# Between two edge layers of a graph network: biases as a row of ones, scaling and products copied out by ScalarE, first picks made ahead

### What does this kernel compute?

```python
# message layer, h = relu(layernorm(x))
msg = relu(h[src] + edge_attr_96)
aggr = segment_sum(msg, dst)
m = relu((h + aggr) @ W1 + b1) @ W2 + b2
x = x + h + relu(m)
# between the layers
h = relu(layernorm(x))
# gate layer: both need edge_input = [h[src], edge_attr_32]
messages = gelu(edge_input @ mW1 + mb1) @ mW2 + mb2
gates = sigmoid(gelu(edge_input @ gW1 + gb1) @ gW2 + gb2)
```

### What does the change do?

- `b2` becomes a 97th row of `w2` and the gate layer's first biases a 97th row of `wh`; the left operands get a row of ones. VectorE's addition of `b2` is folded into the pass that takes the maximum; the second bias becomes a plain copy, by ScalarE.
- The scaling by the inverse root, with the maximum, goes to ScalarE, one instruction for each tile, and ScalarE writes the first float16 part of h beside it. VectorE takes the mean in one pass fewer, and makes the second float16 part after the last group.
- The 25 picks of the gate layer's first pair of groups are made by VectorE ahead of the last two additions of the message layer; the split of the gate bias follows them. The memsets of `ones` and `bias` move to the start of the message layer.

```diff
+def center_rows(nc, link, x, d, square, s):
+    total, var = s[:, 0, :], s[:, 1, :]
+    link(nc.vector.reduce_sum(total, x, AX))
+    link(nc.vector.scalar_tensor_tensor(out=d, in0=spread(total, D), scalar=-1.0 / D, in1=x,
+                                        op0=ALU.mult, op1=ALU.add))
+    link(nc.vector.tensor_tensor(square, d, d, ALU.mult))
+    link(nc.vector.reduce_sum(var, square, AX))
+    link(nc.vector.tensor_scalar(var, var, 1.0 / D, EPS, ALU.mult, ALU.add))
...
@@ message_layer, gpsimd
+            nc.gpsimd.memset(pre.ones[:, :], 1.0)
+            nc.gpsimd.memset(pre.bias[:, :, :], 0.0).then_inc(made, 1)
...
+            pool.wait_ge(gathered, PICKED * (NG // 2))
+            nc.gpsimd.memset(hT[D:D + 1, :], 1.0).then_inc(made, 1)
+            pool.wait_ge(made, 4)
             nc.gpsimd.memset(pre.aggT[:, :], 0.0).then_inc(pre.agg_cleared, 1)
@@ message_layer, scalar
+            for c in range(NG // 2, NG // 2 + 2):
+                act.wait_ge(row_loaded[c % 2], 16 * (c // 2 + 1))
+                nc.scalar.activation(pre.src_near[:, c - NG // 2, :], src_row[:, c % 2, 0:PAIR], ACT.Identity,
+                                     bias=middle[:, 0:1]).then_inc(widened, 1)
...
+            def scale_rows(q):
+                m0, n = GROUPS[q]
+                act.wait_ge(scales_ready, q + 1)
+                for i in range(m0, m0 + n):
+                    last = nc.scalar.activation(h[:, i, :], t[:, i, :], ACT.Relu, scale=s[:, 3, i:i + 1])
+                last.then_inc(normed, 1)
+                act.wait_ge(normed, q + 1)
+                nc.scalar.activation(parts[:, m0:m0 + n, 0:D], h[:, m0:m0 + n, :], ACT.Copy,
+                                     scale=ROW_LIFT).then_inc(rounded, 1)
+
+            def first_out(q):
+                n = GROUPS[q][1]
+                act.wait_ge(first_ready, q + 1)
+                if q >= 2:
+                    act.wait_ge(pre.first_stored[q % 2], 16 * (q // 2))
+                got = sums[0:NP, 0:2, :].rearrange("p b (a d) -> p (b a) d", d=256)
+                nc.scalar.activation(first[:, q % 2, 0:n, :], got[:, 0:n, 0:2 * D], ACT.Copy
+                                     ).then_inc(pre.first_out, 1)
...
-            for turn in range(last_q + 2):
+            for turn in range(last_q + 3):
                 if turn + 1 < last_q:
                     hide(turn + 1)
-                if turn >= 2:
+                if 2 <= turn < last_q + 2:
                     turn_out(turn - 2)
                 if turn < last_q:
                     root(turn)
+                    scale_rows(turn)
+                if turn >= 3:
+                    first_out(turn - 3)
@@ message_layer, vector
+            for j in range(NT):
+                nc.vector.tensor_scalar(pre.gate_pick[:, j, :], pre.src_near[:, 0, :], node_no[:, j:j + 1],
+                                        1.0 / ROW_LIFT, ALU.is_equal, ALU.mult)
             for i in range(LAG):
                 add_total((NG + i) % LAG, steps + (1 + i))
             dve.wait_ge(step_added, steps + (1 + LAG))
             dve.sem_inc(all_summed, 1)
+            (the split of the gate bias into three, as it stood in the gate layer)
...
+            for q, (m0, n) in enumerate(GROUPS):
+                v, to = h[:, m0:m0 + n, :], x[:, m0:m0 + n, :]
                 dve.wait_ge(mixed, q + 1)
+                mixes = sums[0:NP, 4 + q % 2, 0:n * 128].rearrange("p (n w) -> p n w", w=128)[:, :, 0:D]
+                nc.vector.scalar_tensor_tensor(out=v, in0=mixes, scalar=0.0, in1=v, op0=ALU.max,
+                                               op1=ALU.add).then_inc(mixed_out, 1)
                 dve.wait_ge(mixed_out, q + 1)
                 link(nc.vector.tensor_tensor(to, to, v, ALU.add))
+                of = s[:, :, m0:m0 + n]
+                center_rows(nc, link, to, t[:, m0:m0 + n, :], v, of)
+                inverse_root(nc, link, root_asked, root_done, dve, of[:, 1, :], of[:, 2, :], of[:, 3, :],
+                             of[:, 4, :], q + 1)
+                dve.sem_inc(scales_ready, 1)
+            dve.wait_ge(rounded, 1 + len(GROUPS))
+            nc.vector.scalar_tensor_tensor(out=parts[:, :, D:2 * D], in0=h[:, :, :], scalar=ROW_LIFT,
+                                           in1=parts[:, :, 0:D], op0=ALU.mult, op1=ALU.subtract).then_inc(split, 1)
@@ gated_layer, vector
-            make_picks(0, 0)
-            make_picks(0, 1)
-            dve.wait_ge(rounded, 1)
-            nc.vector.scalar_tensor_tensor(out=parts[:, :, D:2 * D], in0=h[:, :, :], scalar=ROW_LIFT,
-                                           in1=parts[:, :, 0:D], op0=ALU.mult, op1=ALU.subtract).then_inc(split, 1)
-            (the split of the gate bias into three)
+            dve.sem_inc(picked, NT)
```

More of the change, by code:

```diff
@@ L25 @@
 EPS = 1e-5
-LOADS = 25
+LOADS = 27
 FAR = 8192.0
@@ L825, in __init__ @@
         self.pick = space[0:NP, :].bitcast(F16).rearrange("p (s t e) -> p s t e", s=2, t=NT)
-        self.hT = space[0:D, 0:N]
+        self.hT = space[0:D + 1, 0:N]
         self.first = space[0:NP, 3136:3136 + 2 * 4 * 2 * D].rearrange("p (i n d) -> p i n d", i=2, n=4)
@@ L834, in __init__ @@
         self.w1 = m.sb("w1", [D + DE, 2 * D], F32)
-        self.wh = m.sb("wh", [D, 2 * D], F32)
+        self.wh = m.sb("wh", [D + 1, 2 * D], F32)
+        self.src_near = m.sb("src_near", [NP, 2, PAIR], F16)
+        self.ones = m.sb("ones", [128, 128], BF16)
+        self.bias = m.sb("bias", [128, 2, 2 * D], BF16)
         self.we = m.sb("we", [4 * DE, 2 * D], F32)
@@ L851, in __init__ @@
         row = lambda v, n: v.unsqueeze(0).to_broadcast([n, v.shape[0]])
-        self.loads = [(self.wh[:, 0:D], mw1[0:D, :]), (self.wh[:, D:2 * D], gw1[0:D, :]),
+        self.loads = [(self.wh[0:D, 0:D], mw1[0:D, :]), (self.wh[0:D, D:2 * D], gw1[0:D, :]),
+                      (self.wh[D:D + 1, 0:D], row(mb1, 1)), (self.wh[D:D + 1, D:2 * D], row(gb1, 1)),
                       (self.w1[:, 0:D], mw1), (self.w1[:, D:2 * D], gw1),
@@ L859, in __init__, with message_layer @@
                       (self.scale[:, :], row(ln_g, NP)), (self.shift[:, :], row(ln_b, NP))]
-def message_layer(nc, g, src_rows, dst, edges, w1, b1, w2, b2, pre):
+def message_layer(nc, g, src_rows, on_src, dst, edges, w1, b1, w2, b2, pre):
     with ExitStack() as ctx:
@@ L877, in message_layer @@
         w1_sb = m.sb("w1", [D, D], F32)
-        w2_sb = m.sb("w2", [D, D], F32)
+        w2_sb = m.sb("w2", [D + 1, D], F32)
         b1_sb = m.sb("b1", [D, 1], F32)
-        b2_sb = m.sb("b2", [NP, D], F32)
+        bias_part = m.sb("bias_part", [NP, 2, 2 * D], BF16)
+        bias_rest = m.sb("bias_rest", [NP, 2, 2 * D], F32)
         both = m.sb("both", [EP, 2 * 4 * NP], F32)
-        hid = both[0:D, :].rearrange("p (i w) -> p i w", i=2)
+        hid = both[0:D + 1, :].rearrange("p (i w) -> p i w", i=2)
         dst_i = both[:, 0:ET].bitcast(I32)
@@ L900, in message_layer @@
         first_ready = m.sem("first_ready")
-        root_asked = m.sem("root_asked"); root_done = m.sem("root_done")
+        root_asked = m.sem("root_asked"); root_done = m.sem("root_done"); scales_ready = m.sem("scales_ready")
         block = ctx.enter_context(nc.Block())
@@ L914, in _ @@
             sp.dma_start(w1_sb[:, :], w1).then_inc(loaded, 16)
-            sp.dma_start(w2_sb[:, :], w2).then_inc(loaded, 16)
+            sp.dma_start(w2_sb[0:D, :], w2).then_inc(loaded, 16)
             sp.dma_start(b1_sb[:, :], b1.unsqueeze(1)).then_inc(loaded, 16)
-            sp.dma_start(b2_sb[:, :], b2.unsqueeze(0).to_broadcast([NP, D])).then_inc(loaded, 16)
+            sp.dma_start(w2_sb[D:D + 1, :], b2.unsqueeze(0)).then_inc(loaded, 16)
             for group in range(NG):
@@ L935, in _ @@
                                      pre.gw1[D:D + DE, :]).then_inc(pre.loaded, 16)
+            for c in range(2):
+                sp.wait_ge(widened, NG // 2 - 1 + c)
+                sp.dma_start(src_row[:, (NG // 2 + c) % 2, 0:PAIR],
+                             on_src[c, :].unsqueeze(0).to_broadcast([NP, PAIR])
+                             ).then_inc(row_loaded[(NG // 2 + c) % 2], 16)
             tiles = pre.table.rearrange("(t p) d -> p t d", p=NP)
@@ L994, in hide @@
                     act.wait_ge(mixed, q - 1)
-                nc.scalar.activation(hid[:, q % 2, 0:n * NP], sums[0:D, 2 + q % 2, 0:n * NP], ACT.Relu,
+                nc.scalar.activation(hid[0:D, q % 2, 0:n * NP], sums[0:D, 2 + q % 2, 0:n * NP], ACT.Relu,
                                      bias=b1_sb[:, 0:1]).then_inc(hidden_out, 1)
@@ L1000, in turn_out @@
                 act.wait_ge(hT_ready, q + 1)
-                nc.scalar.activation(hT[:, m0 * NP:(m0 + n) * NP].rearrange("p (n w) -> p n w", w=NP),
+                nc.scalar.activation(hT[0:D, m0 * NP:(m0 + n) * NP].rearrange("p (n w) -> p n w", w=NP),
                                      sums[0:D, 6 + q % 2, 0:n * 128].rearrange("p (n w) -> p n w", w=128)[:, :, 0:NP],
@@ L1038, in _ @@
             dve.wait_ge(loaded, 80)
```

(57 more changed lines are left out.)

### What did one profiled run look like?

One profiled execution on the slowest core, in us unless ns is written; L12 is line 12 of the kernel. 1 busy time (PEld: TensorE's weight loads), 2 busy tenths in 40 slices (PEclk: granted clock), 3 DMA queues, 4 the chain that ended last, 5 costly groups with the idle time before them and its releaser, 6 DMA issues.

```text
span 3303.6 us, 73960 instructions
## 1 busy us (share of the span) xinstructions
PE 2807.4 (85%) x25677; PEld 2263.3 (69%) x25678; DVE 2368.9 (72%) x6272; ACT 768.1 (23%) x1414; POOL 1212.1 (37%) x1205
## 2 busy tenths in 40 slices
PE   3777777899999988998799999999598888988984
PEld 0211121699999987777699999998476777766763
DVE  6988777753333355325798888887699999999986
ACT  0123455520000005001111111111133333332321
POOL 0000000000000000000577777776177777777771
PEclk9999998889999997999899999999599999999896
DMA  0000000000000000000454444443233333433330
GB/s 29 0 0 0 0 0 0 2 2 2 2 2 2 1 1 5 1 1 10 99 132 117 119 115 117 120 119 77 57 104 103 105 105 106 107 104 101 105 97 22
DMA packets 108156, 180.81 MB, mean 55 GB/s; under 512 B 36346, under 2 KB 69900, under 8 KB 107867
## 3 DMA queue, kind: packets, MB, share of 16 engines
q0 software_dynamic: 47824, 89.19, 11.5%
q1 hardware_dynamic: 60043, 87.59, 9.3%
HBM read 171.88 MB, written 4.80 MB: 53 GB/s over the span
## 4 chain that ended last, share of the span: by engine, by line
POOL 32%; issue 10%; DVE 5%; PE 2%; DMA 1%; DVEq 0%; ACT 0%; POOLq 0%; ACTq 0%
POOL gate_rows L1327 20%; POOL msg_rows L956 13%; DVE pre_space L1030 2%; PE msg_sums L1152 1%; PE msg_sums L1167 0%; DMA first_rows<-pre_space 0%; DVE msg_rows L1054 0%; DVE pre_space L1450 0%; DMA msg_rows<-h_rows,all_src_i 0%; PE gate_sums L1581 0%; ACT msg_src_near L968 0%; DMA msg_src_row<-src_rows 0%; DVE pre_space L1122 0%; DVE msg_rows L1050 0%; DVE all_h L1518 0%
## 5 line engine op out<-in xcount | busy, mean ns | idle before, releaser
L1327 POOL DMA_INDIRECT gate_rows<-first_rows,all_src_i x637 | 655.1, 1028 | 198.3 <-issue 193.8
L956 POOL DMA_INDIRECT msg_rows<-h_rows,all_src_i x539 | 535.0, 993 | 164.1 <-issue 163.8
L943 POOL MEMSET pre_middle<- 125x1 f32 x1 | 0.1, 98 | 1590.8 <-POOLq L649 1590.8
L1152 PE MATMUL msg_sums<-pre_parts,pre_space 125*128 125x192 f16 x6125 | 530.7, 248 | 37.5 <-DVE pre_space L1030 37.3
L1152 PEld LDWEIGHTS msg_sums<-pre_parts,pre_space 125*128 125x128 f16 x6125 | 512.3, 99 | 44.3 <-DVE pre_space L1030 39.1
L579 PE MATMUL hop_sums<-dense_work,dense_counts 125*128 125x192 f16 x6250 | 520.7, 247 | 14.0 <-DVE dense_t L533 6.4
L579 PEld LDWEIGHTS hop_sums<-dense_work,dense_counts 125*128 125x128 f16 x6250 | 517.9, 98 | 16.6 <-DVE dense_t L533 6.9
L1556 PE MATMUL gate_sums<-pre_space,pre_parts 125*96 125x384 f16 x2450 | 459.7, 349 | 5.3 <-DVE pre_parts L1424 5.3
L422 PE MATMUL cnt_sums<-cnt_hot,cnt_near 128*128 x1000 | 347.9, 411 | 118.6 <-DVE cnt_hot L361 113.9
L1556 PEld LDWEIGHTS gate_sums<-pre_space,pre_parts 125*96 125x96 f16 x2450 | 315.3, 132 | 140.5 <-issue 30.8
L1030 DVE TENSOR_SCALAR pre_space<-msg_src_near,pre_node_no 125x640 f16<-125x640 f16 x1225 | 393.6, 395 | 11.6 <-ACT msg_src_near L968 11.3
(11 more groups left out here) (261 smaller groups left out, 3320.7 us busy)
## 6 DMA issues: line engine op xcount, KB each, us to landing
msg_edge<-edges SPq DMA_DIRECT2D x98, 384.0 KB
msg_src_row<-src_rows SPq DMA_DIRECT2D x49, 312.5 KB
gate_edge<-edges SPq DMA_DIRECT2D x98, 128.0 KB
gate_rows<-first_rows,all_src_i POOLq DMA_INDIRECT x637
gate_src_row<-on_src SPq DMA_DIRECT2D x49, 187.5 KB
msg_rows<-h_rows,all_src_i POOLq DMA_INDIRECT x539
gate_inputs<-on_edges SPq DMA_DIRECT2D x49, 48.0 KB, 1.9
first_rows<-pre_space SPq DMA_DIRECT2D x6, 375.0 KB
```

The lines of the kernel that those rows point to most:

```text
L956: nc.gpsimd.indirect_dma_start(out=rows[:, r, k, :], out_offset=None, in_=table, in_offset=bass.IndirectOffsetOnAxis(ap=src_i[:, at:at + 1 ...
L1152: last = nc.tensor.matmul(got[group % 2][:, n, 0:2 * D], pick[:, c % 2, j, i * EP:(i + 1) * EP], parts[:, j, :], start=(j == 0), stop=(j = ...
L1327: nc.gpsimd.indirect_dma_start(out=rows[:, r, k, :], out_offset=None, in_=table, in_offset=bass.IndirectOffsetOnAxis(ap=src_i[:, at:at + 1 ...
```

### How fast was the old version?

| what | value |
|---|---|
| profiled execution, its own time | 3305.37 us |
| its span | 3303.6 us |
| GpSimd, indirect DMA of the gate layer (L1327) | 637 instructions, 655.1 us busy |
| VectorE, last one-hot of the message layer (L1078) | begins at 2305.53 us |
| VectorE, one pass over four tiles, 125x384 f32 (L1106, L1109, L101, L107) | 0.554 to 0.558 us each |
| VectorE, second bias, 125x768 (L1122) | 0.958 us each |
| ScalarE, 96x500 out of PSUM (L1001, L995) | 0.573 and 0.662 us |
| TensorE, table product of one group (L1208), late groups | 2.89 us |
| last two stores of the table | 5.65 and 5.66 us |
| VectorE, split of h (L1424) | from 2386.79 us, 2.65 us |
| GpSimd, IOTA then first gather of the message layer | 2.80 us; gather at 1599.81 us |

### What did the forecast say?

The prediction took GpSimd's 637 gathers to bound the gate layer, so the kernel's end moves with the first gather. It summed -6 + 3.7 + 0.5 - 2.3 = -4 us to 3296.5 us, range 3288 to 3303.

### Faster or slower?

Run time stayed within half a per cent, down by 0.36%.

The changed kernel takes 3288.51 us, the median of 6 runs (3286.02 to 3290.39), against 3299.99 us before (6 runs); the ratio is 0.9964, with a 95% interval of 0.9951 to 0.9976. Timed again beside the kernel before, in more runs (7 against 12), the ratio was 0.9974 (0.9963 to 0.9985): 3290.39 against 3298.66 us.

A forecast was written before the change was run, and what follows sets the result against it.

The forecast's parts named there:

- the term won between the layers: From first mixed group to the gate layer's first gather: less VectorE work per group, 6 us taken as won.
- the low clock: Between the layers: TensorE's clock nearer 1.2 than 2.4 GHz, so its work makes over 7 us in the full turns.
- ScalarE's order: Between the layers: scaling, part and copy precede ScalarE's next hidden activation; the table's product waits for the previous group's copy.
- The picks ahead of the last additions: End of the message layer: 25 picks, 5.91 us, now ahead of the last additions; TensorE's start 3.7 us later.
- The memsets: Start of the message layer: memsets ahead of its gathers cost 0.5 us.
- The head of the gate layer: Gate layer's first gathers: the 2.89 us one beside the split of h should take 0.95, neighbours less; 2.3 us back.

### Why was the prediction right, and where not?

The prediction was 3296.5 us, within a range of 3288 to 3303, and took "within 0.2%" for the likeliest (0.61, against 0.31 for faster by more). The time was 3288.51 us, 0.36% less, 0.5 us inside the range; the second timing gave 0.26% less. The direction held; the size was short, and the outcome was not the one held likeliest. It added four terms: 6 us won between the layers, 3.7 us lost by the picks, 0.5 us by two memsets, 2.3 us won where the gate layer begins.

**The main cause is the term won between the layers.** VectorE does two passes of 0.56 us, a small one and the second bias less for each group, so the gate layer's first gather, which sets off the gathers that bound the rest of the kernel, comes sooner after the first group. Two traces of before show 63.42 and 63.34 us for that stretch, three of after 55.28, 55.83 and 54.91: 8.0 us less. With this work alone changed and the first picks left in the gate layer, it took 54.40 us and the kernel 0.9975 of before (0.9958 to 0.9993); with the moved picks and splits alone it took 64.24 us and the kernel 1.0004 (0.9995 to 1.0014). Both kernels have the two memsets early, too.

**That term was mis-sized: 6 us forecast, 8.0 us measured.** VectorE alone was put at 5.2 us a group and 12 us in all, of which 6 were to be left, since TensorE at the low clock and ScalarE's order would stretch the full turns (those with a table product) to over 7 us. Measured: 5.17 us a group for the first five, TensorE being about a group ahead there; only the sixth took 7.49 us. By stretch (us, busy time and count on TensorE, its weight loads, VectorE, ScalarE and GpSimd, granted clock, DMA share, GB/s) the traces show, in this order, the changed kernel up to its last group and from there to the gather; its second and its third trace up to the last group; and the kernel with one ScalarE copy moved ahead, both stretches:

```profile
2316.71:2350.05 33.34, 27.03 (x96) 21.15 (x94) 26.08 (x73) 15.66 (x43) 0.00 (x0) 0.56 0.08 24
2350.05:2371.99 21.94, 11.33 (x34) 8.90 (x34) 5.52 (x16) 7.55 (x18) 0.18 (x2) 0.57 0.33 98
2317.96:2351.30 33.34, 28.74 (x96) 22.15 (x94) 26.08 (x72) 15.55 (x43) 0.00 (x0) 0.50 0.08 22
2320.95:2353.24 32.29, 25.31 (x96) 19.67 (x94) 26.07 (x73) 15.55 (x43) 0.00 (x0) 0.61 0.08 21
2320.80:2351.82 31.02, 25.42 (x102) 19.87 (x101) 26.08 (x73) 16.25 (x44) 0.00 (x0) 0.61 0.10 29
2351.82:2369.30 17.48, 8.56 (x29) 6.10 (x28) 5.51 (x16) 6.60 (x17) 0.17 (x1) 0.60 0.38 114
```

Before, the last group began 42.20 us after the first and the gather 21.22 us later. So 8.9 us were won up to the last group (42.20 less 33.34) and 0.7 us lost behind it. The clock stayed near 1.2 GHz (0.56; before 0.58), as forecast.

**Part of VectorE's gain was given back by ScalarE's order and by the low clock, as forecast in kind.** The order: the copy of a table group stood behind the root and the scaling of a later group, and TensorE idled 2.41 us for it ahead of the second table product and 3.12 us ahead of the fourth. At the same mean clock up to the last group (0.61), the kernel with that copy moved ahead of the root took 31.02 us and the third trace of the changed kernel 32.29 us. The clock: in the second trace it was 0.50 throughout, and VectorE's fifth group, too, stood 0.82 us for TensorE and came after 5.84 us, not 5.17. From the first group to the gather the moved copy gave 48.50 us, 6.4 to 7.3 us less than the three traces of the changed kernel, and 4.8 us by the timings (3285.55 against 3290.39 us). But TensorE's part ran faster there as well: its 130 instructions of the stretch were busy 33.98 us, in the three traces of the changed kernel 38.36, 40.45 and 37.18 us. How the gain divides between order and clock is not shown.

**The picks ahead of the last additions** were put at 3.7 us later for TensorE's start, from 5.91 us of picks and some 3.5 us that VectorE had free before; these two alone leave 2.4 us, and the rest of the 3.7 was not worked out. From the message layer's last gather to the first product it was 11.76 and 11.05 us before, 14.85, 14.85 and 14.18 us after: 3.2 us. Right in mechanism and near in size.

**The memsets** were put at 0.5 us: from GpSimd's first instruction of the message layer to its first gather it was 3.21 us before and 3.71 us after. Right.

**The head of the gate layer** was put at 2.3 us back, as no gather runs beside VectorE's picks and split of h any more. The first sixteen gathers were busy 17.57 and 17.56 us before, 15.62, 15.50 and 15.59 us after: 2.0 us. Right. The Trainium skill ("GPSIMD Engine Reference", "1. Specifications") says that GpSimd shares its SBUF interfaces with VectorE and contends with VectorE's instructions in a 2-port performance mode or with two SBUF inputs; the trace agrees: beside the split of h, which reads two SBUF tiles, a gather took 2.89 us, by itself 0.95 us.

With measured sizes the sum is -8.0 + 3.2 + 0.5 - 2.0, so -6.3 us, where the two ratios said -11.5 us (by the interval -8 to -16) and -8.6 us (-5 to -12). **What lies between, 2 to 5 us, stays open.** It is seen in the traces in the stretch of the gathers, less the busy time of the first sixteen: 831.3 and 831.1 us before; 823.2, 829.8 and 823.2 us after. But the kernel with the moved parts alone, whose gate layer is the changed kernel's own, took 835.5 us for it, and one with the gate layer of before took 827.7 us. So an emptier start of the gate layer does not by itself make them faster; whether those microseconds come from the change or from scatter between executions, these runs do not tell. By the measured terms alone the time would have been near 3294 us, well inside the range; that the first timing fell 0.5 us from its edge is this open part, and the forecast has no say in it.

### What carries over to other kernels?

Where one engine streams a whole layer without a wait, work ahead of the layer wins time only through the start of its first instruction there: measure from the last thing that gates it backwards. When work goes from the engine that sets the pace to an idle one, look at the order in which the idle one takes it: here a copy that TensorE waited for stood behind work of a later group, and moving it ahead took 6.4 to 7.3 us from the stretch, a faster clock in that trace included, and 4.8 us from the kernel's time; the whole move had won 8.0 us. Work moved off one head lands on another: the picks cost 3.2 us ahead of the last additions and saved 2.0 us of collisions, no measurable difference alone.

### What did the runs show of the hardware that was not expected?

- What a gather loses beside VectorE depends on where it falls. The same 25 picks made three of the gathers beside them 0.1 us longer each in the kernel before (1.05, 1.04 and 1.07 us for 0.95), and in the kernel with the work between the layers alone changed they held a single one for 4.27 us, where it began 1.67 us after the first pick (2372.22 less 2370.55).
- The same program's 637 gathers differed by 6.4 us in busy time from one execution to the next (645.1, 651.5 and 645.0 us in three traces), with the idle time between them unchanged at 193.8 us. The 651.5 us fell in a set of runs in which the kernel before, too, took 12 us more (3312.45 us against 3299.99 and 3298.66), though its own gathers did not (654.7 us against 655.1).
- The same program was granted a different clock between the layers from one execution to the next: 0.56, 0.50 and 0.56 from the first group to the gather. The product of the second table group took 2.89, 2.90 and 1.85 us, and the whole stretch 55.28, 55.83 and 54.91 us.
